# A third of the expert tiles moved in between the last attention batches

### Which function is being tuned?

```python
x = x + _L0_gnn_ref(_layernorm(x), adj, ...)          # attention over adj, elu, hyperbolic maps
# experts, on xf = _layernorm(x):
top_w, top_i = jax.lax.top_k(xf @ Wg + bg, 2)
top_w = jax.nn.softmax(top_w, axis=-1)
w_dense = jnp.sum(jax.nn.one_hot(top_i, E) * top_w[..., None], axis=1)
for e in range(E):                                     # E = 8, H = 512
    h = jax.nn.gelu(xf @ W1[e] + b1[e], approximate=False)
    out = out + w_dense[:, e:e + 1] * (h @ W2[e] + b2[e])
x = x + out
```

### Which lines change?

A first table is made from the batches placed so far, with full tiles only, and its 24 slots are put in between the steps of batches `n`, `m` and `l`: slots 0 to 9 before the last batch's places are known, 10 to 23 beside the counting for the second table of the other 48. PSUM's banks are given out anew (two for the first layer instead of four, one each for transpose and result in the first eight slots). The second layer reads its weights in place, at an address that TensorE loads into a register, in place of VectorE's copy; the first layer's bias travels with its weights. The gate weights of the last three batches come from a tanh in place of an exponential and a reciprocal. Results get eight buffers instead of four.

```diff
         te = at("te", [P, 2, GB, D], F32, SCR + 12480)

-        w1 = at("w1", [P, E * H], F32, RAW)[:]
-        w2 = at("w2", [P, E * H], F32, RAW + 16384)[:]
+        w1b = at("w1b", [P, E, HB], F32, RAW)
+        w2 = at("w2", [P, E * H], F32, RAW + E * HB * 4)[:]
+        w1bf = w1b[:].rearrange("p e h -> p (e h)")
         xs = at("xs", [P, 8, ROW], F32, MASK)[:]
         xsT = at("xsT", [P, 4, P], F32, MASK + 4160)[:]
-        w1c = at("w1c", [P, 4, H], F32, MASK + 6208)[:]
...
+        w1c = at("w1c", [P, 4, HB], F32, MASK + 6208)[:]
         hT = at("hT", [P, 4, H], F32, MASK + 22592)[:]
         b2c = at("b2c", [P, 8, D], F32, MASK + 30784)[:]
-        b1c = at("b1c", [P, 4, HK], F32, MASK + 34880)[:]
         ya = at("ya", [P, 2, D], F32, MASK + 34944)[:]
-        ys = at("ys", [P, 4, D], F32, MASK + 35968)[:]
...
+
+        def early(s):
+            return isinstance(s, int) and s < EARLY
+
+        def turned_bank(s, j):
+            return ps[7 if early(s) or j % 2 else 2][:, 0:P]
+
+        def result_bank(s, j):
+            return ps[6 if early(s) or j % 2 else 3][:, 0:D]
...
-            masked(sp, PIECES - 3)
-            masked(sp, PIECES - NP + AQ)
-            sp.dma_start(w1, w1_in).then_inc(s_w, 16)
+            masked(sp, PIECES - 2)
+            sp.dma_start(w1b[:, :, 0:H], w1_in.rearrange("p (e h) -> p e h", e=E)).then_inc(s_w, 16)
             masked(sp, PIECES - 1)
             sp.dma_start(w2, w2_in).then_inc(s_w, 16)
+            sp.dma_start(b2b[:], b2_in.partition_broadcast(P)).then_inc(s_w, 16)
+
+            def load(s, j):
+                rb = sp.value_load(tabi[0:1, 0, bass.ds(s, 1)], min_val=0, max_val=E * REGION + (SPARE - 1) * P)
+                sp.dma_start(xs[:, j, :], disp[bass.ds(rb, P), :]).then_inc(s_xsw[j], 16)
+
+            def row_buffer_free(s):
+                sp.wait_ge(s_T, s - 7)
+                sp.wait_ge(s_ys, s - 7)
+                sp.wait_ge(s_yi, s - 7)
+
+            for b in range(GB):
+                sp.wait_ge(s_sc[b % XR], 16 * TOP * GB * (b // XR + 1))
+            sp.wait_ge(s_spare, 16)
+            sp.wait_ge(s_tab, 1)
             sp.wait_ge(s_at, 2 * NB)
-            sp.dma_start(b2b[:], b2_in.partition_broadcast(P)).then_inc(s_w, 16)
+            for s in range(FIRST_SLOTS):
+                if s >= 8:
+                    row_buffer_free(s)
+                load(s, s % 8)

...
             sp.wait_ge(s_padz, 1)
             sp.wait_ge(s_pad, 1)
@@ -397,29 +430,17 @@
                 last = sp.value_load(padrow[0:1, e:e + 1], min_val=0, max_val=E * REGION - P)
                 sp.dma_start(disp[bass.ds(last, P), :], pad[:, e, :]).then_inc(s_pd, 16)
...
-            sp.wait_ge(s_spare, 16)
-            sp.wait_ge(s_tab, 1)
+            sp.wait_ge(s_tab, 2)
             for i in range(XR):
                 sp.wait_ge(s_sc[i], 16 * TOP * GB * len(range(i, NB, XR)))
             sp.wait_ge(s_pd, 16 * E)
...
-            with sp.Fori(1, SLOTS // 8) as o:
+            with sp.Fori(FIRST_SLOTS // 8, SLOTS // 8) as o:
...
-                    pool.indirect_dma_start(planes, bass.IndirectOffsetOnAxis(yid[:, j:j + 1], axis=0),
-                                            ys[:, j, :], None).then_inc(s_yo[j], 16)
+
+            def results_out(s, j):
+                pool.wait_ge(s_ys, s + 1)
+                pool.wait_ge(s_yi, s + 1)
+                pass_wait(j, s_yp)
+                pool.indirect_dma_start(planes, bass.IndirectOffsetOnAxis(yid[:, j:j + 1], axis=0),
+                                        ys[:, j, :], None).then_inc(s_yo[j], 16)
+
+            for b in range(NB - 3):
+                dispatch(b)
+            padding_rows()
+            dispatch(NB - 3)
+            for s in range(4):
+                results_out(s, s)
+            dispatch(NB - 2)
+            for s in range(4, 10):
+                results_out(s, s % YR)
+            dispatch(NB - 1)
+            for s in range(10, FIRST_SLOTS):
+                results_out(s, s % YR)
+            with pool.Fori(FIRST_SLOTS // YR, SLOTS // YR) as o:
+                for j in range(YR):
+                    results_out(YR * o + j, j)


...
-            pe.wait_ge(s_gw, 32)
+            pe.wait_ge(s_gw, 48)
             for b in range(1, NB):
                 batch(b)
-            gate(NB - 4)
-            rows_of_sums(NB - 1, 1)
-            places(NB - 4)
-            for b in range(NB - 3, NB):
-                turn(b)
-                gate(b)
-                places(b)
-
-
             def turn_rows(s, j):
                 pe.wait_ge(s_xsw[j], 2 * (s - j) + 16)
-                if not (isinstance(s, int) and s < 2):
-
+                if early(s) and s >= 1:
+                    pe.wait_ge(s_Tc, s)
+                elif not early(s):
+                    if isinstance(s, int) and s == EARLY:
+                        pe.wait_ge(s_e2, NB)
                     pe.wait_ge(s_Tc, s - 1)
-                pe.transpose(ps[(4, 7)[j % 2]][:, 0:P], xs[:, j, 0:D], ident[:]).then_inc(s_T, 1)
+                pe.transpose(turned_bank(s, j), xs[:, j, 0:D], ident[:]).then_inc(s_T, 1)
...
                 pe.wait_ge(s_Tc, s + 1)
                 pe.wait_ge(s_tw, s + 1)
-                if not (isinstance(s, int) and s < 4):
-                    pe.wait_ge(s_ge, s - 3)
+                if isinstance(s, int) and s < 2:
+                    pe.wait_ge(s_ev, NB)
+                else:
+                    pe.wait_ge(s_ge, s - 1)
                 for k in range(HK):
-                    m = mmul(ps[j % 4][:, k * P:(k + 1) * P], w1c[:, j % 4, k * P:(k + 1) * P], xsT[:, j % 4, :],
+                    m = mmul(ps[j % 2][:, k * P:(k + 1) * P], w1c[:, j % 4, k * P:(k + 1) * P], xsT[:, j % 4, :],
                              start=True, stop=True)
                 m.then_inc(s_L1, 1)

             def layer2(s, j):
+                e = pe.value_load(tabi[0:1, 1, bass.ds(s, 1)], min_val=0, max_val=E - 1)
                 pe.wait_ge(s_ge, s + 1)
-                if not (isinstance(s, int) and s < 2):
+                if early(s) and s >= 1:
+                    pe.wait_ge(s_ya, s)
+                elif not early(s):
                     pe.wait_ge(s_ya, s - 1)
                 for k in range(HK):
-                    m = mmul(ps[5 + j % 2][:, 0:D], hT[:, j % 4, k * P:(k + 1) * P],
-                             w2c[:, j % 4, k * P:(k + 1) * P], start=(k == 0), stop=(k == HK - 1))
+                    m = mmul(result_bank(s, j), hT[:, j % 4, k * P:(k + 1) * P],
+                             w2[:, bass.ds(e * H + k * P, P)], start=(k == 0), stop=(k == HK - 1))
                 m.then_inc(s_L2, 1)

-            pe.wait_ge(s_w, 64)
+            l, m, n, o = NB - 1, NB - 2, NB - 3, NB - 4
+            gate(o)
+            rows_of_sums(l, 1)
+            places(o)
+            turn(n)
+            pe.wait_ge(s_w, 48)
             pe.wait_ge(s_tab, 1)
             turn_rows(0, 0)
             turn_rows(1, 1)
+            turn_rows(2, 2)
+            turn_rows(3, 3)
             layer1(0, 0)
-            turn_rows(2, 2)
             layer1(1, 1)
-            turn_rows(3, 3)
+            gate(n)
+            layer1(2, 2)
+            layer1(3, 3)
+            layer2(0, 0)
+            turn_rows(4, 4)
+            places(n)
+            layer2(1, 1)
+            layer2(2, 2)
+            layer2(3, 3)
+            turn_rows(5, 5)
+            layer1(4, 4)
+            turn_rows(6, 6)
+            layer1(5, 5)
+            turn_rows(7, 7)
+            turn(m)
+            gate(m)
+            layer1(6, 6)
+            layer1(7, 7)
+            layer2(4, 4)
+            places(m)
+            layer2(5, 5)
+            turn_rows(8, 0)
+            turn_rows(9, 1)

             def slot_step(s, j):
                 if not isinstance(s, int) or s + 2 < SLOTS:
@@ -691,9 +756,17 @@
                 if not isinstance(s, int) or s + 4 < SLOTS:
                     turn_rows(s + 4, (j + 4) % 8)

-            for s in range(8):
-                slot_step(s, s)
-            with pe.Fori(1, SLOTS // 8 - 1) as o:
+            slot_step(6, 6)
+            turn(l)
+            slot_step(7, 7)
+            gate(l)
+            slot_step(8, 0)
+            slot_step(9, 1)
+            places(l)
+            for s in range(10, FIRST_SLOTS):
+                slot_step(s, s % 8)
+            pe.wait_ge(s_tab, 2)
+            with pe.Fori(FIRST_SLOTS // 8, SLOTS // 8 - 1) as o:
                 for j in range(8):
                     slot_step(8 * o + j, j)
...
+            def gate_tanh(b):
+                act.wait_ge(s_dl, b + 1)
+                act.activation(bv[:, 24, :], bv[:, 23, :], ACT.Tanh, scale=0.5).then_inc(s_de, 1)
...
+                    act.wait_ge(s_L2, s - 3)
+                for k in range(HK):
+                    m = act.activation(hT[:, j % 4, k * P:(k + 1) * P], ps[j % 2][:, k * P:(k + 1) * P], ACT.Gelu,
+                                       bias=w1c[:, j % 4, H + k:H + k + 1])
...
+            def weigh(s, j):
```

(339 more changed lines are left out.)

47 lines of the change are left out of this document (17 added, 30 removed).

### What did one profiled run look like?

One profiled execution on the slowest core, in us unless ns is written; L12 is line 12 of the kernel. 1 busy time (PEld: TensorE's weight loads), 2 busy tenths in 40 slices (PEclk: granted clock), 3 DMA queues, 4 the chain that ended last, 5 costly groups with the idle time before them and its releaser, 6 DMA issues.

```text
span 446.5 us, 9344 instructions
## 1 busy us (share of the span) xinstructions
PE 337.5 (76%) x2213; PEld 296.9 (66%) x2213; DVE 289.2 (65%) x1218; ACT 273.7 (61%) x891; POOL 169.7 (38%) x243
## 2 busy tenths in 40 slices
PE   0824999999899979898830230899999999999600
PEld 0722777787678857777620220899999999999600
DVE  0698955567768787695667866266666666666335
ACT  1362744878887876877645010587888878888500
POOL 4000000000000726254677365066666667666700
PEclk9985999989979988989755555699999999999955
DMA  4999979999999999958211012122222222222189
GB/s 90 382 421 421 408 305 426 421 421 422 421 421 382 369 392 382 371 179 366 84 54 42 24 51 84 46 73 74 61 74 69 71 66 76 67 69 66 43 268 302
DMA packets 34497, 97.82 MB, mean 219 GB/s; under 512 B 5922, under 2 KB 20512, under 8 KB 26016
## 3 DMA queue, kind: packets, MB, share of 16 engines
q1 hardware_dynamic: 29968, 87.94, 52.4%
q0 software_dynamic: 4496, 9.52, 6.0%
HBM read 85.29 MB, written 12.14 MB: 218 GB/s over the span
## 4 chain that ended last, share of the span: by engine, by line
PE 54%; DVE 15%; ACT 13%; DMA 5%; issue 5%; POOL 3%; SPq 3%; POOLq 0%; DVEq 0%
PE ps L665 15%; PE ps L674 14%; PE ps L558 12%; PE ps L570 3%; POOL disp L485 3%; DMA x<-in_x_rows 2%; DVE mask L979 2%; PE ps L525 2%; PE ps L656 2%; PE ps L581 2%; PE ps L580 2%; ACT te L804 1%; ACT sqj L796 1%; ACT L809 1%; ACT L801 1%
## 5 line engine op out<-in xcount | busy, mean ns | idle before, releaser
L558 PE MATMUL ps<-mask,g 128*128 128x512 f32 x448 | 115.5, 418 | 2.1 <-ACT mask L842 2.1
L558 PEld LDWEIGHTS ps<-mask,g 128*128 128x128 f32 x448 | 89.2, 203 | 22.1 <-ACT mask L842 2.5
L470 POOL TENSOR_TENSOR still<-nhalf 128x1 f32<-128x1 f32 x80 | 17.7, 222 | 221.8 <-DVE slot L1313 176.2
L901 ACT ACTIVATE hT<-ps,b1c 128x128 f32<-128x128 f32 x288 | 81.8, 374 | 2.9 <-PE ps L665 2.6
L665 PE MATMUL ps<-xsT,w1c 128*128 128x128 f32 x576 | 78.8, 282 | 0.0
L493 POOL DMA_INDIRECT planes<-ys,yid x72 | 74.2, 1031 | 12.1 <-issue 11.5
L485 POOL DMA_INDIRECT disp<-xrow,slot x64 | 71.3, 1115 | 18.3 <-issue 18.2
L674 PE MATMUL ps<-w2c,hT 128*128 128x128 f32 x576 | 75.8, 275 | 0.0
L979 DVE TENSOR_SCALAR mask<-raw 128x2048 fp32r<-128x2048 int32 x57 | 69.1, 1220 | 6.1 <-PE ps L558 3.7
L665 PEld LDWEIGHTS ps<-xsT,w1c 128*128 128x128 f32 x576 | 72.4, 197 | 0.2
L674 PEld LDWEIGHTS ps<-w2c,hT 128*128 128x128 f32 x576 | 70.0, 192 | 0.0
(11 more groups left out here) (223 smaller groups left out, 522.9 us busy)
## 6 DMA issues: line engine op xcount, KB each, us to landing
raw<-in_adjT SPq DMA_DIRECT2D x64, 1024.0 KB, 8.9
xs<-disp SPq DMA_DIRECT2D x72, 65.0 KB
w<-in_w SPq DMA_DIRECT2D x2, 2048.0 KB, 9.9
yplane<-planes SPq DMA_DIRECT2D x16, 256.0 KB, 6.0
x<-in_x_rows SPq DMA_DIRECT2D x4, 512.0 KB, 9.0
xT<-in_xT SPq DMA_DIRECT2D x4, 512.0 KB, 9.4
out<-x SPq DMA_DIRECT2D x8, 256.0 KB, 5.3
planes<-ys,yid POOLq DMA_INDIRECT x72
```

The costliest lines, as they stand in the source:

```text
L558: m = mmul(ps[par][:], g[:, k, HALF * h + a, :], edges[:, a], start=(h == 0 and a == 0 and k == 0), stop=(h == 1 and a == HALF - 1 and k = ...
L901: m = act.activation(hT[:, j % 4, k * P:(k + 1) * P], ps[j % 4][:, k * P:(k + 1) * P], ACT.Gelu, bias=b1c[:, j % 4, k:k + 1])
```

### What were the times without the change?

| | |
|---|---|
| time, median of three runs | 445.88 us (442.53 to 445.88) |
| profiled execution | 448.36 us, span 446.5 us |
| TensorE / VectorE / ScalarE / GpSimd busy | 337.5 / 289.2 / 273.7 / 169.7 us |
| span by the chain that ended last | TensorE 54%, VectorE 15%, ScalarE 13%, DMA 5%, issue 5%, GpSimd 3% |
| last batch's addresses written | 264.8 us |
| first matmul of a slot / end of the last slot's matmuls | 281.1 us / 420.5 us |

### What happened to the run time?

New time over old: 1.0116, so slower.

The changed kernel takes 450.94 us (449.96 to 451.17), the kernel before 445.03 us on the same chip: a ratio of 1.0116, with a 95% interval of 1.0076 to 1.0155 (the quotient of the medians is 1.013). The profiled execution of the kernel before (448.36 us) was a long one for its kernel, that of the changed one (449.96 us) a short one, so the two traces lie 1.6 us apart and the medians 5.9 us.

What follows compares the result with a forecast made beforehand. The prediction took TensorE to bound the part of the kernel that the change moves. 36 us gained less 27 us of delay less 3 us of starving left 6 us gained: 440 us, between 428 and 452 us.

Steps and rivals of the forecast that it cites:

- 36 us from ten slots: Slots before the last batch's addresses: with that moment fixed, 62 slots of 1.94 us end at 385 instead of 421 us.
- 27 us by which these addresses are delayed: Last three batches: VectorE's 28 us of added work against 12.5 us idle, and half-clock matmuls, delay the addresses 27 us.
- 3 us of starving: Ahead of the 25th slot: padding writes (8.64 us) after the first 24 slots' loads starve TensorE for about 3 us.
- The steady loop: Slots in steady state: keeps 1.94 us a slot; second weight copy leaves VectorE, TensorE's register load overlaps earlier matmuls.

Runs made afterwards that it cites:

- one counting: The changed kernel with its eight padding writes sent one by one between the loads of slots 16 to 23: 442.50 us, ratio 0.9903 to the kernel before.

### Why was the prediction wrong?

The forecast was 440 us, a gain of 6 us; the change lost 5.9 us. The forecast's sum was: 36 us from ten slots that pass before the last batch's addresses, less 27 us by which these addresses are delayed, less 3 us of starving ahead of the 25th slot.

The two traces give the same sum measured. Between the last batch's addresses and the end of the last slot's matmuls lay 155.7 us before (264.8 to 420.5 us) and lie 128.6 us after (294.4 to 423.0 us). In these 128.6 us, against steps of 1.90 us, TensorE loses 6.0 us where VectorE counts for the second table beside the slots, and 9.1 us where it starves ahead of the 25th slot and then runs at half clock; without the two it would be 113.5 us. So the measured sum is 42.2 us from the slots that had passed, less 29.6 us of delay, less 9.1 us of starving, less 6.0 us of counting: 2.5 us lost in the two profiled executions. The other 3.4 us between the medians lie in executions that left no trace. The first term came out larger than its 36 us because about 60 steps of 1.90 us were left behind the addresses, and not 62 of 1.94 us.

Main cause of the measured slowdown: the early slots delay the last batch by 29.6 us, which leaves 12.6 us of the 42.2 us, and the starving (9.1 us, forecast at 3) and the counting (6.0 us, not in the forecast's sum) cost 15.1 us.

- **The starving turned the sign.** Three us were forecast. TensorE idled 6.36 us ahead of the 25th slot, because the eight padding writes (8.50 us) stood in one piece between the loads of the first 24 slots and that of the 25th, and then it worked on at half clock: against steps of 1.90 us it came out 9.1 us late. The writes left only at 313.1 us, since the loads ahead of them in SP's order had waited 10.8 us for row buffers after the addresses were written; and the 25th load left at 323.95 us, since SP waits for the writes to land (1.2 us). With the padding writes alone moved between the loads, the kernel took 442.50 us, 0.990 of the time of the kernel before, where the change as it was took 1.012. The mechanism had been named, and its size was off by a factor of three: the forecast counted the wait and not the clock behind it, and put the wait itself too low.
- **The delay was sized about right, and it is the larger loss.** 27 us were forecast and 29.6 us measured. Ten slots in a row cost 19 us of steps. With the ten slots taken out from between the batches as well, the last batch's addresses came at 265.5 us and the kernel took 436.63 us, 0.978 of the time of the kernel before. Its trace shows where the gain lies: with the early table the slots start at 265.1 us and not at 281.1 us, without the 16 us of scatter, padding and loading, while a steady step takes 1.90 us in both kernels. Mixing the slots into the batches gives part of that gain back. Which part of the mixing costs most (second layers of 2.07 us at half clock that wait for one result bank, weight fetches on VectorE, reloads of ScalarE's tables) was read from the trace and not isolated; the run without the early slots in between also went back to the old gate and to two banks from the first slot on.
- **The counting was left out of the sum.** The forecast gave VectorE's work for the second table no price. It is done on VectorE between the steps of slots 10 to 13, and the first layers of slots 15 to 18 wait there for their weight copies: six steps took 17.4 us instead of 11.4 us, with a stretch at half clock. In the run without the early slots in between, where the clock did not fall there, the same six steps took 15.5 us. With most of the counting done twice, TensorE's idle time there grew from 3.6 to 9.1 us and the kernel took 4.6 us more than with one counting.
- **The steady loop was right.** The forecast kept the step and let TensorE load its register while earlier matmuls run. TensorE loads a register for each second layer and is busy for 92.00 of 92 us, with first layers 1.90 us apart. In the kernel before they are 1.90 us apart too, from 287.5 us on; the forecast's 1.94 us was an average that took in that kernel's start at half clock. The Trainium skill states a queue of 64 instructions for TensorE and of 8 for VectorE ("Advanced Engine Details and Errata", Engine Queue Depths). The trace agrees as far as it goes: TensorE shows no gap at its register loads, VectorE one of 0.79 us behind the counting. No run here shows that the queues' depth is the reason.

### What carries over to other kernels?

Work moved into the gaps of a latency-bound chain isn't free because the engines are idle there: price it by what it adds to the chain, hand-over by hand-over and at the clock that is granted there, and compare with starting the same work in one piece as soon as its inputs are known. When a table or a queue is split in two, look at what stands in order between the first part's last load and the second part's first; a block of 8.5 us there costs its wait and the clock after it. A stage that one engine fills at 1.90 us a step has room for another engine's counting only as far as that engine's own steps are shorter. Here VectorE's own steps took 1.05 us where nothing held them (weight copies at 309.50 and 310.55 us), and the counting came between them in pieces of 1.5 to 2.6 us; smaller pieces over more steps were not tried.

### What did the runs show of the hardware?

TensorE's clock fell after pauses that were each below 2 us: in the changed kernel it had idled 0.28, 1.16 and 1.97 us ahead of three steps in a row, and the next eight records took 1.79 us instead of 1.06. The granted clock was 1.00 from 296 to 299 us and 0.55 from 306.9 to 310.7 us, so nearly all of that at the lower level, 1.2 GHz:

```profile
298.59 1.13 PE L699 MATMUL ps<-xsT,w1c 128*128 128x128 f32 x8 [0.28 <-issue]
...
301.89 1.13 PE L699 MATMUL ps<-xsT,w1c 128*128 128x128 f32 x8 [1.16 <-issue]
...
305.98 1.13 PE L699 MATMUL ps<-xsT,w1c 128*128 128x128 f32 x8 [1.97 <-issue]
306.95 1.79 PE L711 MATMUL ps<-w,hT 128*128 x8
```

In the run without slots between the batches, pauses of 0.49, 1.91 and 0.73 us ahead of the same slots left it at 1.00 throughout (281 to 306 us):

```profile
296.10 1.13 PE L695 MATMUL ps<-xsT,w1c 128*128 128x128 f32 x8 [0.49 <-issue]
...
300.19 1.13 PE L695 MATMUL ps<-xsT,w1c 128*128 128x128 f32 x8 [1.91 <-issue]
...
303.08 1.13 PE L695 MATMUL ps<-xsT,w1c 128*128 128x128 f32 x8 [0.73 <-issue]
304.12 1.15 PE L707 MATMUL ps<-w,hT 128*128 x8
```

What decides between the two outcomes isn't shown.
